# An audio block with attention and 16 experts on one core: order of half 0's and half 1's small work, and the matmuls of zeros

## The chip, the core and the metric

One core of a Trainium2 chip. The metric is the device time of one execution in microseconds (us), lower is better; several runs of the same program are compared by their median.

## What is computed

The input x is 64 clips of 125 frames of 16 features. Everything is float32. Cut to what matters:

```python
h = tok(x)            # patches of 16 frames, stride 8 -> 14 tokens per clip, 256 -> 64, LayerNorm, gamma, beta
h = h + attn(layernorm(h))   # 8 heads, sigmoid(8 * q.k) in place of softmax, relu(wv @ Wo)
h = h + ffn(layernorm(h))

def attn(x):          # per clip: qkt = q k^T; wv = sigmoid(qkt * 8) v; relu(wv @ Wo)
def ffn(x):           # 16 experts, 64 -> 128 -> 64
    logits = x @ gate_w + gate_b
    vals, idx = top_k(logits, 2); w = softmax(vals)
    expert_out = relu(x @ w1 + b1) @ w2 + b2     # for every expert
    y = x + sum of w * expert_out[idx]
    return layernorm(y) * gamma + beta
```

There are 896 tokens of width 64. The kernel computes all 16 experts for all tokens and weights them with a gate row that is zero for all but two.

## The kernel before, in words

The 896 tokens are 8 tiles of 112 (8 clips of 14); up to the attention's transposes a tile has 128 rows, 16 slots per clip. The first stages run by GROUPS of two tiles (0 to 3), the later ones by halves of four tiles (half 0 is tiles 0 to 3, half 1 is tiles 4 to 7). Each engine has its own program, written out by hand: a list of steps in a fixed order, in which each step waits on counting semaphores (pe_, act_, dve_, pool_ by the engine that raises them, ld_ by the load). An engine takes its steps strictly in that order, so the order of the list and the semaphores set all of the schedule. The steps by engine:

TensorE (from L705 on): keep_warm (L617, products of zeros that nobody reads); the product that scales the centring matrix (L756, needs gc of VectorE); the folded token weights wf (L761), the rows shift and shift2 (L763, L765); embed(i), L626, 8 records per group; fold_weights, L634, of query and key into a_w and of value and output into m_w (16 records each); features_first(i), L641, transposes of xd; queries(h, ps), L647; masks(h), L653; scores(h, ts), L661; attend(h), L674; project(h), L686; residual_base(h), L694; residual(h), L700, which raises pe_hc; features_first2(h), L707, transposes of the normalised tiles; gate_logits(h), L714; gates_first(h), L721, transposes of the gates; then the experts, layer1(k), L730, and layer2(k), L739, for 16 steps k of two experts each (steps 0 to 7 are half 0, 8 to 15 half 1); collect, L744 and L749, adds up for the last LayerNorm. A matmul of float32 is two records.

ScalarE: move_ steps copy from PSUM to SBUF (move_xff L286, move_t L291, move_y L302, move_o L307, move_xs2 L311, move_gT L320); first_squares, second_squares and final_squares (L259) give the sums of squares for the variances, sigmoids(h) L296, third_norm(h) L278 scales two of the four tiles, gate_shares(h) L315 the two softmax shares, hidden(k) L328 the relu of layer1. VectorE: embed_shift(i) L400 adds the shift and frees the group's bank, second_centred(i) L408 makes hc, second_norm(i) L418 makes xd, its own move_ steps (L443, L448, L452, L457), third_moments(h) (bn_stats L425, bn_aggr L428, L431), third_norm(h) L464, third_residual(h) L477, gates_start(h) (L485 to L496: logits, top 8, gap, index search and the one-hot rows), gates_end(h) L502 to L504, and gated(k) L509, which weights the output of layer2(k) by a gate row. GpSimd raises each variance to -0.5 (inverse_root, L232) in the order of the list ROOTS, and adds the parts into acc (L241).

What orders the work around the change: layer2(k) waits for gated(k - 3), layer1(k) for hidden(k - 2). gated(k) needs its gate row as a broadcast over the partitions: half h's gates are copied (move_gT), written to DRAM by the SP queue (L207), and read back by eight loads, in CHUNKS of 1, 1, 2 and 4 steps, two loads each (L212); SP starts them when the write has landed. The third LayerNorm of a half needs pe_hc, its moments or squares, one root, then third_norm on two engines, then features_first2. For half 1 the order on ScalarE is hidden(1), move_gT(0), hidden(2), third_norm(1), move_xs2(1), hidden(3), hidden(4), gate_shares(1).

## Time and profile before

| | |
|---|---|
| median of 3 runs | 80.79 us (80.60 to 80.86) |
| the profiled execution, its own time | 80.21 us |
| its span, first to last instruction | 78.4 us |
| TensorE, VectorE, ScalarE, GpSimd busy | 67.3, 38.5, 35.9, 23.9 us |
| granted TensorE clock, mean | 0.999 |

The span leaves out 1.8 us of the execution around the instructions. The profile's times are microseconds from the start of the span. A row of the timeline merges like instructions that follow one another on an engine (x4 is four of them); the bracket behind it is the idle time of the engine before it and who ended it. The chain is followed back from the last instruction, at each step to what released it. SPq is the queue that issues transfers.

### The profile page before, as it was taken

How to read it: one execution, taken by the hardware profiler on the slowest of the kernel's cores; microseconds unless marked ns; L12 is line 12 of the kernel's file. 1: busy time of each engine (PE TensorE's matmuls, PEld its weight loads, DVE VectorE, ACT ScalarE, POOL GpSimd, SP SyncE). 2: the span in 40 equal slices, each digit the busy share in tenths (PEclk: the TensorE clock that was granted, in tenths of full speed). 3: DMA queues.
4: the chain of work that ended last, by engine and by line, in shares of the span. 5: the costliest groups of instructions: out<-in, count | busy, mean ns of one | idle time of the engine just before them, and what ended most of it. 6: DMA issues, size and time to landing. Idle time of an engine off the chain costs nothing.

```text
span 78.4 us, 1741 instructions
## 1 busy us (share of the span) xinstructions
PE 67.3 (86%) x652; PEld 37.5 (48%) x652; DVE 38.5 (49%) x144; ACT 35.9 (46%) x102; POOL 23.9 (30%) x31
## 2 busy tenths in 40 slices
PE   5899999899799969999937980999999999999700
PEld 2199999446248735576303610433324462327700
DVE  0212268495274157966332443843633664976180
ACT  0620678383472143461755065259495609470200
POOL 2000157642000022000500000489755285565160
PEclk9999999999999999999999999999999999999999
DMA  0899930000000000000003679910589920020002
GB/s 0 175 357 341 414 142 0 0 0 8 0 0 8 4 8 0 0 4 0 0 15 84 193 218 212 217 26 15 167 231 260 229 54 0 0 59 0 0 0 59
DMA packets 4861, 6.86 MB, mean 87 GB/s; under 512 B 1491, under 2 KB 4211, under 8 KB 4854
## 3 DMA queue, kind: packets, MB, share of 16 engines
q1 hardware_dynamic: 4246, 6.02, 27.5%
q10 hardware_dynamic: 608, 0.74, 3.3%
q8 instruction: 5, 0.08, 0.4%
q14 instruction: 2, 0.02, 0.1%
HBM read 6.47 MB, written 0.29 MB: 86 GB/s over the span
## 4 chain that ended last, share of the span: by engine, by line
PE 80%; ACT 5%; DVE 4%; DMA 3%; POOL 2%; issue 2%; POOLq 1%; DVEq 0%; ACTq 0%
PE bank L730 18%; PE bank L739 17%; PE bank L626 7%; PE bank L647 5%; PE bank L686 4%; PE bank L749 3%; PE bank L617 3%; DMA norm<-in_norm_dram 3%; PE bank L634 2%; ACT h1e L328 2%; POOL rstd L232 2%; PE bank L714 2%; PE bank L661 2%; PE bank L694 2%; PE bank L744 2%
## 5 line engine op out<-in xcount | busy, mean ns | idle before, releaser
L328 ACT ACTIVATE h1e<-bank,rows 128x448 f32<-128x448 f32 x32 | 18.0, 633 | 16.3 <-PE bank L730 16.3
L232 POOL TENSOR_TENSOR rstd<-var,mhalf 128x2 f32<-128x2 f32 (+2 forms) x13 | 9.9, 770 | 33.6 <-DVE var L431 19.3
L241 POOL TENSOR_TENSOR acc<-acc,part 128x448 f32<-128x448 f32 x12 | 13.6, 1133 | 17.7 <-DVE part L509 16.8
L730 PE MATMUL bank<-xs,w_sb 64*128 64x448 f32 x64 | 15.3, 571 | 0.0
L739 PE MATMUL bank<-h1e,w_sb 128*64 128x448 f32 x64 | 14.1, 555 | 0.0
L509 DVE SCALAR_TENSOR_TENSOR part<-bank,rows,gbc 128x448 f32<-128x448 f32 (+1 forms) x15 | 9.6, 650 | 8.4 <-PE bank L739 7.5
L730 PEld LDWEIGHTS bank<-xs,w_sb 64*128 64x128 f32 x64 | 5.6, 185 | 6.4 <-ACT h1e L328 4.2
L739 PEld LDWEIGHTS bank<-h1e,w_sb 128*64 128x64 f32 x64 | 3.7, 135 | 8.4 <-ACT h1e L328 5.7
L617 PE MATMUL bank<-idle 128*128 128x512 bf16 x16 | 6.0, 458 | 0.9 <-POOL idle L222 0.9
L626 PE MATMUL bank<-wf,xT 128*128 128x130 f32 x32 | 5.8, 362 | 0.0
L626 PEld LDWEIGHTS bank<-wf,xT 128*128 128x128 f32 x32 | 5.6, 274 | 0.1
L425 DVE BATCH_NORM_STATS2 stats<-bank 112x6 f32<-112x64 f32 x14 | 2.2, 220 | 4.7 <-PE bank L749 2.8
L647 PE MATMUL bank<-xff,a_w 64*128 64x448 f32 x16 | 3.8, 571 | 0.8 <-DVE xff L443 0.8
L686 PEld LDWEIGHTS bank<-ysb,m_w 64*64 64x64 f32 x128 | 3.1, 133 | 1.0 <-issue 1.0
L686 PE MATMUL bank<-ysb,m_w 64*64 64x112 f32 x128 | 3.5, 259 | 0.0
L400 DVE TENSOR_TENSOR y<-bank,shift 128x260 f32<-128x260 f32 x4 | 1.7, 428 | 3.3 <-PE bank L626 3.3
L296 ACT ACTIVATE att<-bank 128x448 f32<-128x448 f32 x4 | 2.0, 540 | 2.9 <-PE bank L661 2.9
L448 DVE COPY tT<-bank 128x448 f32<-128x448 f32 x4 | 2.5, 620 | 1.3 <-PE bank L647 1.2
L452 DVE COPY ysb<-bank 128x448 f32<-128x448 f32 x5 | 2.8, 617 | 0.4 <-PE bank L674 0.4
L721 PE MATMUL bank<-const,g 112*16 112x112 f32 x8 | 1.1, 260 | 2.1 <-DVE g L504 2.1
L531 DVE SCALAR_TENSOR_TENSOR res<-dev,rstd,h1b 112x64 f32<-112x64 f32 x8 | 2.7, 390 | 0.1
L707 PE MATMUL bank<-const,twice 112*128 112x112 f32 x8 | 1.2, 273 | 1.8 <-ACT twice L278 1.8
(93 smaller groups left out, 83.0 us busy)
## 6 DMA issues: line engine op xcount, KB each, us to landing
gbc<-gates_dram SPq DMA_DIRECT2D x4, 448.0 KB, 6.3
w_sb<-in_w_dram SPq DMA_DIRECT2D x2, 512.0 KB, 6.1
gbc<-gates_dram SPq DMA_DIRECT2D x8, 112.0 KB, 2.9
gbc<-gates_dram SPq DMA_DIRECT2D x4, 224.0 KB, 3.9
qk_w<-in_qk_dram ACTq DMA_DIRECT2D x1, 384.0 KB, 4.2
vo_w<-in_vo_dram SPq DMA_DIRECT2D x1, 384.0 KB, 5.4
xT<-in_x_dram SPq DMA_DIRECT2D x2, 132.0 KB, 3.5
xT<-in_x_dram SPq DMA_DIRECT2D x1, 260.0 KB, 5.2
```

Source lines behind the costliest of these rows:

```text
L232: nc.gpsimd.tensor_tensor(rstd[r, n, at], var[r, n, at], mhalf[r, at], ALU.pow).then_inc(pool_rstd, 1)
L241: nc.gpsimd.tensor_tensor(acc[:, h, :], acc[:, h, :], part[:, k % 3, :], ALU.add).then_inc(pool_acc, 1)
L328: nc.scalar.activation(h1e[:, k % 3, i, :], bank[Z_BANK[k % 2][i]][:, 0:N], ACT.Relu, bias=b12T[:, 2 * p + i:2 * p + i + 1]).then_inc(act_ ...
L452: nc.vector.tensor_copy(ysb[:, h, q, :, :, :].rearrange("p a c w -> p (a c w)"), bank[Y_BANK[h][q]][:, 0:N]).then_inc(dve_ysb, 1)
L509: return nc.vector.scalar_tensor_tensor(out=part[:, k % 3, at] if p else acc[:, h, at], in0=bank[OUT_BANK[k % 3]][:, at], scalar=b12T[:, E ...
L531: last = nc.vector.scalar_tensor_tensor(out=res[:, t, :], in0=dev3[:, t, :], scalar=rstd[0:T, 3, t:t + 1], in1=h1b[:, t, :], op0=ALU.mult, ...
L617: mm(bank[bk][:, :], idle[:, :], idle[:, :].unsqueeze(1).broadcast_to([128, 4, 128]), start=True, stop=True)
L626: last = mm(embedded(i)[:, j, :], xT[:, at:at + ROW], wf[:, c, :], start=(c == 0), stop=(c == 1))
L647: mm(bank[T_BANK[h][p]][:, 0:N], a_w[r, p, :, :].rearrange("k i n -> k (i n)"), xff[r, h, :].rearrange("k (b s) -> k b s", s=SLOT)[:, :, 0:P],
L686: last = mm(bank[O_BANK[h][i]][tp * D:(tp + 1) * D, 0:T], m_w[r, a % HP, a // HP, :], ysb[r, h, :, tp, a, :], start=(a == 0), stop=(a == H ...
L730: mm(bank[Z_BANK[k % 2][i]][:, 0:N], w1_sb[r, p, :], xs2[r, h * N:(h + 1) * N], start=True, stop=True).then_inc(pe_z, 1)
L739: last = mm(bank[OUT_BANK[k % 3]][i * D:(i + 1) * D, 0:N], w2_sb[:, 2 * p + i, :], h1e[:, k % 3, i, :], start=True, stop=True)
```

## The change

The program's arithmetic for the result is the same; the third LayerNorm's variance of each half is now split: ScalarE takes sums of squares for its two tiles and VectorE moments for its two. Five instead of four products of zeros stand at the front, and the other places where keep_warm stood after it, eleven products in all, have none. On TensorE group 0's embedding stands ahead of shift2, the folds stand between the embeddings, scores(0) in two halves around group 2's transposes, residual(0) ahead of scores(1), layer1(0) ahead of gate_logits(0), layer1(3) ahead of gate_logits(1) and layer1(5) ahead of gates_first(1). ScalarE's casts of apart move behind the squares of group 3. third_norm(1) moves ahead of hidden(2), gate_shares(1) ahead of hidden(4), move_y(1, 0) ahead of move_xs2(0). VectorE's gates_start is cut in two: gates_pick has the index search, and gates_end(1) moves behind gated(0).

```diff
--- before.py
+++ after.py
@@ -150,9 +150,9 @@
...
                  (3, FINAL[2])]
-        SQUARES = [(0, GROUPS[0]), (0, GROUPS[1]), (1, GROUPS[0]), (0, GROUPS[2]), (1, GROUPS[1]), (0, GROUPS[3]),
-                   (1, GROUPS[2]), (1, GROUPS[3]), (3, FINAL[1])]
-        MOMENTS = [(2, tiles(0)), (2, tiles(1)), (3, FINAL[0]), (3, FINAL[2])]
+        SQUARES = [(0, GROUPS[0]), (0, GROUPS[1]), (1, GROUPS[0]), (1, GROUPS[1]), (0, GROUPS[2]), (0, GROUPS[3]),
+                   (1, GROUPS[2]), (1, GROUPS[3]), (2, tiles(0)[0::2]), (2, tiles(1)[0::2]), (3, FINAL[1])]
+        MOMENTS = [(2, tiles(0)[1::2]), (2, tiles(1)[1::2]), (3, FINAL[0]), (3, FINAL[2])]
 
...
@@ -224,10 +224,11 @@
...
             def inverse_root(n, ts):
-                if (n, ts) in SQUARES:
-                    pool.wait_ge(act_sq, SQUARES.index((n, ts)) + 1)
-                else:
-                    pool.wait_ge(dve_var, MOMENTS.index((n, ts)) + 1)
+                for part_ts in ((ts[0::2], ts[1::2]) if n == 2 else (ts,)):
+                    if (n, part_ts) in SQUARES:
+                        pool.wait_ge(act_sq, SQUARES.index((n, part_ts)) + 1)
+                    else:
+                        pool.wait_ge(dve_var, MOMENTS.index((n, part_ts)) + 1)
                 r, at = slice(0, ROW if n < 2 else T), slice(ts[0], ts[-1] + 1)
...
@@ -268,6 +269,10 @@
...
 
+            def third_squares(h):
+                act.wait_ge(pe_hc, h + 1)
+                square_sums(2, tiles(h)[0::2], lambda t: attended(h, 0)[:, t % TH // 2, 0:D + 1])
+
             def final_squares(n):
...
@@ -330,25 +335,25 @@
...
             nc.scalar.copy(wf[:, 1, :], bank[WF_BANK[1]][:, 0:WIDE]).then_inc(act_wf, 1)
-            act.wait_ge(ld_apart, 16)
-            nc.scalar.copy(apart_j[:, :], apart_raw[:, 0:128])
-            nc.scalar.copy(apart_i[:, :], apart_raw[:, 128:]).then_inc(act_apart, 1)
             first_squares(0)
             first_squares(1)
-            second_squares(0)
-            first_squares(2)
-            second_squares(1)
             act.wait_ge(pe_fold_qk, 1)
...
                            ).then_inc(act_a, 1)
-            first_squares(3)
+            second_squares(0)
+            second_squares(1)
+            first_squares(2)
             move_xff(0)
...
                            ).then_inc(act_m, 1)
+            first_squares(3)
+            act.wait_ge(ld_apart, 16)
+            nc.scalar.copy(apart_j[:, :], apart_raw[:, 0:128])
+            nc.scalar.copy(apart_i[:, :], apart_raw[:, 128:]).then_inc(act_apart, 1)
             second_squares(2)
+            move_t(0, 0)
             second_squares(3)
-            move_t(0, 0)
             move_t(0, 2)
...
@@ -357,22 +362,24 @@
...
             move_o(0)
+            third_squares(0)
             sigmoids(1)
             third_norm(0)
+            move_y(1, 0)
             move_xs2(0)
-            move_y(1, 0)
             act.wait_ge(ld_rows, 16)
...
             move_o(1)
+            third_squares(1)
             hidden(1)
             move_gT(0)
+            third_norm(1)
             hidden(2)
-            third_norm(1)
             move_xs2(1)
             hidden(3)
+            gate_shares(1)
             hidden(4)
-            gate_shares(1)
             for k in range(5, LAST + 1):
...
@@ -427,12 +434,12 @@
...
                 link(last)
-                at = slice(ts[0], ts[-1] + 1)
+                at = slice(ts[0], ts[-1] + 1, ts.step)
                 nc.vector.tensor_scalar(var[0:T, n, at], mv[:, n - 2, at, 1], EPS, None, ALU.add).then_inc(dve_var, 1)
...
                 dve.wait_ge(pe_hc, h + 1)
-                moments(2, tiles(h), lambda t: attended(h, t % 2)[:, t % TH // 2, 1:D + 1])
+                moments(2, tiles(h)[1::2], lambda t: attended(h, 1)[:, t % TH // 2, 1:D + 1])
 
...
@@ -492,6 +499,8 @@
...
                 link(last)
+
+            def gates_pick(h):
                 both = [T, TH, 2, E]
...
@@ -545,30 +554,30 @@
...
             nc.vector.tensor_copy(shift[:, D + 2:], bank[SHIFT_BANK][:, D + 2:WIDE]).then_inc(dve_shift, 1)
+            dve.wait_ge(dve_shift, 1)
+            embed_shift(0)
             dve.wait_ge(pe_shift2, 1)
             nc.vector.tensor_copy(shift2[:, :], bank[SHIFT2_BANK][:, 0:D + 1]).then_inc(dve_shift2, 1)
-            dve.wait_ge(dve_shift, 1)
-            embed_shift(0)
             embed_shift(1)
...
             second_centred(0)
-            embed_shift(2)
-            second_centred(1)
-            embed_shift(3)
-            second_norm(0)
             dve.wait_ge(pe_fold_qk, 1)
...
                                   ).then_inc(dve_a, 1)
+            second_centred(1)
+            embed_shift(2)
+            second_norm(0)
+            embed_shift(3)
             second_norm(1)
+            dve.wait_ge(pe_fold_vo, 1)
+            nc.vector.tensor_copy(m_w[:, :, 1, :], bank[FOLD_BANK[1][1]][:, 0:HP * D].rearrange("p (h n) -> p h n", n=D)
+                                  ).then_inc(dve_m, 1)
             move_xff(1)
...
             second_centred(3)
-            dve.wait_ge(pe_fold_vo, 1)
-            nc.vector.tensor_copy(m_w[:, :, 1, :], bank[FOLD_BANK[1][1]][:, 0:HP * D].rearrange("p (h n) -> p h n", n=D)
-                                  ).then_inc(dve_m, 1)
             move_t(0, 1)
+            move_t(0, 3)
             second_norm(2)
-            move_t(0, 3)
             second_norm(3)
...
@@ -584,14 +593,17 @@
...
             move_o(1)
+            gates_pick(0)
             gates_end(0)
...
             gates_start(1)
-            gates_end(1)
+            gates_pick(1)
             for k in range(LAST):
                 gated(k)
+                if k == 0:
+                    gates_end(1)
                 if k == 10:
...
@@ -723,6 +735,7 @@
...
                 h, p = STEPS[k]
+                pe.wait_ge(act_xs2, h + 1)
                 if k >= 2:
...
@@ -751,7 +764,7 @@
...
             pe.wait_ge(pool_idle, 1)
-            keep_warm(4, 7)
+            keep_warm(5, 7)
             pe.wait_ge(dve_gc, 1)
...
@@ -762,28 +775,26 @@
...
                stop=True).then_inc(pe_shift, 1)
+            pe.wait_ge(dve_wf, 1)
+            pe.wait_ge(act_wf, 1)
+            embed(0)
             mm(bank[SHIFT2_BANK][:, 0:D + 1], tokbe.broadcast_to([D, ROW]), centre_mean, start=True,
                stop=True).then_inc(pe_shift2, 1)
-            pe.wait_ge(dve_wf, 1)
-            pe.wait_ge(act_wf, 1)
-            for i in range(len(GROUPS)):
-                embed(i)
+            embed(1)
             pe.wait_ge(ld_qk, 16)
             fold_weights(qk_w, FOLD_BANK[0], pe_fold_qk)
+            embed(2)
+            embed(3)
             pe.wait_ge(ld_vo, 16)
...
             fold_weights(vo_w, FOLD_BANK[1], pe_fold_vo)
-            pe.wait_ge(dve_y, 1)
-            keep_warm(2, E_BANK[0])
             pe.wait_ge(ld_const, 16)
...
             features_first(0)
-            keep_warm(2, E_BANK[0])
             pe.wait_ge(dve_a, 1)
...
             pe.wait_ge(dve_y, 4)
-            keep_warm(1, E_BANK[0])
             pe.wait_ge(act_xff, 1)
...
@@ -791,12 +802,12 @@
...
             masks(0)
-            features_first(2)
             pe.wait_ge(act_t, 2)
             pe.wait_ge(dve_t, 2)
-            scores(0, range(TH))
+            scores(0, range(0, TH // 2))
+            features_first(2)
+            scores(0, range(TH // 2, TH))
             features_first(3)
-            keep_warm(1, T_BANK[0][0])
             pe.wait_ge(act_xff, 2)
...
@@ -807,21 +818,17 @@
...
             residual_base(0)
+            residual(0)
             pe.wait_ge(act_t, 4)
             pe.wait_ge(dve_t, 4)
-            scores(1, range(0, TH // 2))
-            residual(0)
-            scores(1, range(TH // 2, TH))
-            keep_warm(2, O_BANK[0][0])
+            scores(1, range(TH))
             attend(1)
-            keep_warm(1, SPARE)
             features_first2(0)
+            pe.wait_ge(ld_w1, 16)
             pe.wait_ge(dve_h1b, 2)
-            keep_warm(2, Z_BANK[0][1])
+            layer1(0)
             pe.wait_ge(ld_gw, 16)
             gate_logits(0)
-            pe.wait_ge(ld_w1, 16)
-            layer1(0)
             project(1)
...
@@ -833,12 +840,12 @@
...
             layer2(1)
+            layer1(3)
             gate_logits(1)
-            layer1(3)
             layer2(2)
             layer1(4)
+            layer1(5)
             gates_first(1)
-            layer1(5)
             layer2(3)
...
```

## Rows read from the trace of the kernel before

**Rows 1.** Busy time, share of the span and instructions by engine, from the page.

```profile
PE 67.3 (86%) x652; PEld 37.5 (48%) x652; DVE 38.5 (49%) x144; ACT 35.9 (46%) x102; POOL 23.9 (30%) x31
```

**Rows 2.** Chain that ended last, in order of time: start us, us, what.

```profile
6.08 5.70 PE bank L626 x32
...
13.72 0.54 PE bank L617 x2
...
15.16 0.44 DVE xff L443
...
15.73 1.77 PE bank L647 x8
...
18.51 1.07 PE bank L661 x62
...
20.55 1.02 PE bank L647 x4
```

**Rows 3.** Windows for the embeddings' line L626 on TensorE: stretch, length, busy (instructions), PEclk.

```profile
9.50:10.00 0.50, 0.50 (x4) 1.00 1.09 436
...
10.50:11.00 0.50, 0.50 (x7) 1.00 0.25 98
```

**Rows 4.** Timeline 0 to 20: start us, us, engine, line, operation, idle time before.

```profile
0.94 1.89 PE L617 MATMUL bank<-idle 128*128 128x512 bf16 x4 [0.94 <-POOL idle L222]
...
3.15 0.48 PE L756 MATMUL bank<-norm,gc 64*64 64x65 f32 x2 [0.33 <-DVE gc L540]
...
8.03 0.56 ACT L335 CAST apart_i<-apart_raw 3x448 fp32r<-3x448 f32 x1
...
9.43 0.70 POOL L232 TENSOR_TENSOR rstd<-var,mhalf 128x2 f32<-128x2 f32 x1 [8.51 <-ACT junk L259]
...
13.66 0.42 DVE L418 TENSOR_TENSOR xd<-hc,rstd 128x256 f32<-128x256 f32 x1 [0.37 <-POOL rstd L232]
...
16.98 1.06 ACT L291 COPY tT<-bank 128x448 f32<-128x448 f32 x2
```

**Rows 5.** Chain that ended last, later part.

```profile
27.61 0.64 DVE stats L425 x4
...
28.94 1.02 POOL rstd L232
...
30.66 0.60 PE bank L707 x4
...
31.97 0.83 PE bank L714 x7
...
33.74 1.69 PE bank L686 x64
...
40.01 1.14 ACT h1e L328 x2
...
41.15 0.52 ACT twice L278 x2
...
41.72 0.60 PE bank L707 x4
...
48.90 0.55 PE bank L721 x4
...
50.40 1.65 PE bank L739 x8
...
73.67 0.53 ACT junk L259 x4
```

**Rows 6.** Timeline 28 to 53, columns as in rows 4.

```profile
28.23 0.98 ACT L296 ACTIVATE att<-bank 128x448 f32<-128x448 f32 x2 [2.13 <-PE bank L661]
...
34.42 0.29 DVE L496 TENSOR_TENSOR one<-rows,at 112x128 f32<-112x128 f32 x1
...
39.23 0.33 SPq L207 DMA_DIRECT2D gates_dram<-gT  x1
...
52.74 0.69 DVE L509 SCALAR_TENSOR_TENSOR part<-bank,rows,gbc 128x448 f32<-128x448 f32 x1 [0.71 <-DMA gbc<-gates_dram]
```

## The prediction

> **What bounds the kernel now.** First the totals: TensorE is busy 86% of the span, 67.3 us, twice as long as any other engine [rows 1]. So ask of each edit what it does to the moment at which TensorE may go on. Then the chain in order of time shows where those moments are. Up to 13.72 us it is the embeddings (L626) and, behind them, the folded weights [rows 2]. From 50.40 it is layer1 and layer2 alternating at 1.65 to 1.7 us per pair of steps [rows 5], which the change does not touch. Between them lie 36.68 us: the matmuls of zeros (L617), copies on other engines that TensorE waits for, and two holes, before 41.72 (the normalised second half, L707) and before 48.90 (the gates' transposes, L721) [rows 5]. The forecast is the question of when the changed kernel reaches the point that now lies at 50.40.
>
> **The change, part by part.** I walk the new orders with durations of this trace, taking about 0.05 us from one engine's end to another's start.
>
> *Zeros in the front.* The four matmuls of zeros end at 2.83, and the next real one starts at 3.15, after its table gc [rows 4]. A fifth, at the pace of those four (0.43 us), ends near 3.2: between 0 and 0.1 us, I take 0.
>
> *Front order.* L626 starts at 6.08 because shift2's product runs first; ahead of it the group 0 embedding starts near 5.76. Total TensorE work up to 13.72 (where now the zeros start [rows 2]) is the same in another order, so I keep 13.72. What matters then is the side chain: half 0 no longer waits behind half 1's work. xd of group 1 stays at about 14.1 (now 13.66 to 14.08 [rows 4]), since the root before it, 0.70 us on GpSimd [rows 4], still follows squares, which follow hc(1). After 13.72 the zeros between the transposes are gone; the first two took 0.54 us on the chain [rows 2]. Transposes of group 0 run 13.72 to 13.95, those of group 1 14.12 to 14.35, and VectorE, after its m_w copy (0.42, as a record of that width takes [rows 4]), moves xff(1) at 14.52 to 14.94 where it now starts at 15.16 [rows 2]. Queries start at about 15.08 instead of 15.73: **0.65 gained**.
>
> *Queries to scores.* Scores start when ScalarE's two tT copies are there. ScalarE now issues, from 14.26: m_w (0.28), squares of group 3 (0.49), the two apart casts, moved here from 7.83 (0.56 for the larger [rows 4], with the small one issued 0.2 ahead 0.76), squares (0.49), tT, squares (0.49), tT (0.53 each, from 1.06 for two [rows 4]). That ends at 17.64 with 0.1 us of overlap between instructions (a pair of squares is four records, 0.53 us with its latency [rows 5]) and at 18.3 without it. So scores start between 17.7 and 18.35 (now 18.51 [rows 2]); I take 17.7, as the pairs of squares in this trace follow one another at 0.49. Group 2's transposes slip between two halves of the scores, group 3's behind, so xff(3) ends near 19.95 and queries(1) starts at 20.08 instead of 20.55: **0.47**.
>
> *To half 0's LayerNorm.* From there TensorE is fed up to the residual: project(0) at 23.6, and its 1.69 us (project(1)'s [rows 5]) end at 25.3. residual(0) now goes before all scores of half 1 and not between them, one half of scores (0.54, half of 1.07 [rows 2]) earlier: it ends near 26.55 (now 27.6, where the statistics start [rows 5]). The LayerNorm then has two tiles instead of four on VectorE; with four the root starts 1.33 us behind the first statistics; with two, half of the 0.64 for statistics goes and half as much again for the aggregates, which leaves 0.85 [rows 5]. ScalarE's two squares take 0.53, as in the tail [rows 5], beside them, while scores(1) still run. The root of four columns costs 1.02 [rows 5] as before; it is done at 28.5, and is no longer the last to arrive. Sigmoids(1), 0.98 us [rows 6], run 27.73 to 28.7, attend(1) to 29.7; the normalised tiles are there by 29.3. Features_first2(0) starts at 29.7 instead of 30.66: **0.95**. Its cover is attend; were that gone, ScalarE's third_norm behind the sigmoids would be next at 29.3.
>
> *Zeros and gate logits.* Transposes end at 30.3, the xs2 copy at 30.85; ScalarE does move_y(1, 0) before it, inside the transposes. layer1(0) starts at 30.9 with gate_logits behind it; both together take 1.77 as now (31.97 to 33.74 [rows 5]), and project(1) starts at 32.67 instead of 33.74: **1.07**.
>
> *Third norm 1.* VectorE takes the index search and comparison (gates_pick, about 1.0: it ends at 34.71 [rows 6], and gates_start before it near 33.7) behind move_o(1), adds gates_end (two records like the comparison's 0.29, with their waits 0.53), ends the gates at 36.2 and has two tiles' moments at 37.05; root to 38.1. ScalarE's third_norm(1) now stands before hidden(2), not behind it: it now waits for two hidden copies, until 40.01+1.14, and ends at 41.67 [rows 5], and would end at 38.8. TensorE itself reaches these transposes at about 38.94 (now 40.01 [rows 5], less 1.07). So the 1.71 us hole before 41.72 is filled: **2.78**. A quarter of a microsecond of delay on VectorE's path costs that much less.
>
> *Gates 1.* layer2(1), layer1(3), gate_logits(1), layer2(2), layer1(4), layer1(5) follow from 39.54 to 45.0. Gate logits are out at 42.2, the gap at 43.1, the shares (now ahead of hidden(4)) at 43.4; VectorE does the pick, then gated(0) (0.68), then gates_end (0.53) until 45.35. Transposes then start at 45.4, hence layer2(3), the present 50.40, at 45.95. The wait left is 0.4 us against 2.04 before 48.90, where in the kernel before the shares stand behind hidden(4). **Sum: 50.40 - 45.95 = 4.45 us, made of 2.4 for the eleven matmuls of zeros at 0.22 and 3.3 for the two holes, less 1.3 of waits that the zeros had covered and that now stand bare.** I round to 4.4.
>
> The steady part and the tail are taken unchanged. The sum is against the profiled execution, 80.21 us: 75.8. The median shown is 80.79, 0.58 higher, so the forecast on that scale is 80.79 - 4.4 = **76.4 us**.
>
> **What speaks against it: the clock.** Four matmuls of zeros take 1.89 us in the front [rows 4], 0.43 from one to the next, and two take 0.54 of the chain at 13.72 [rows 2]: the lower level, 1.2 GHz, and the higher one, 2.4. L626 starts 4 in half a microsecond at 9.5 and 7 at 10.5 [rows 3], while the column of the granted clock reads 1.00 in both; the pace is the better witness. Before the rise TensorE had been busy without a break since 4.1 us, where the products for wf begin. Later holes of 1.71 and 2.04 us did not bring it down [rows 5]. The Trainium skill, "TensorE: Matmul & The Clock Gate", Part 1, says that the throttled state is the default, that activity releases it and idleness brings it back. By that rule removing eleven fillers is a risk and adding one in the front may be a gain; both are rivals below.
>
> **Rivals.**
> *Gate loads become the bound.* Half 0's gates leave at 39.23 on SP, and gated(4) waits for their last load until 52.74 [rows 6]: 13.5 us for the round trip. With gT(0) 1.07 us earlier that is 51.65, while all else moves up 4.4. layer2(7), which needs gated(4)'s 0.69 us done at 52.4, is due at about 52.65: 0.2 to 0.3 us to spare. If the loads take 1 us longer, the gain falls to 3.6; together with the ScalarE crossing of 0.65 (scores at 18.35) it is 3.5: **77.3 us**. For: the margin is thin; against: the path is moved as a whole. The second half's gate write now leaves near 46.7, while the first half's loads still run; were it held until 51.7, its loads, 10.5 us in all as the first half's, would land near 62.4, still ahead of layer2(15).
>
> *The clock rises early.* If the closed gap at 2.83 makes it rise before the embeddings, 18 of the 32 records of L626 (6.08 to 10.05 at 0.22 each) lose half of it: 2.0 us: **74.4 us**. Against: the front held nearly unbroken work from 3.15 on and the clock still rose only at 10.
>
> *The clock stays low: slower.* Folds of 64 rows now stand between the embeddings, and gaps follow each transposition from 13.95 on. If the rise at 10 does not come and the clock stays at 1.2 GHz until queries(1) at 20, some 8.4 us of busy time there double, of which about 2 fill waits: 76.4 + 6 = **82.4 us**. It decides from the point where 4.4 us of full-speed work has been done at half speed, that is if the level is still low at about 19 us. Against: total work before 10 us is the same kind. A fall in 27.6 to 31, where 1.14 and 0.6 us of idleness stand without fillers, would cost 1 to 3 us and leave a gain of 1.5 to 3.4.
>
> *The change doesn't shorten the holes* (a late VectorE keeps L707 and L721 waiting): only the fillers and the order of the scores count, 1.5 to 2 us: 79.
>
> **Chances.** Forecast 0.50, with its own range of 75.8 to 77.0; gate loads or ScalarE's crossing, 0.20; early clock, 0.14; clock partly lost, gain still left, 0.06; holes stay, 0.03; slower, 0.06; nothing, 0.01. The range that leaves out at most 2 in 10 goes from the early clock to the gate loads with 0.5 us for their unknown ends: 74.2 to 77.9. A measurement of this kernel tells apart 0.3%, 0.24 us. Faster by more: 0.92; within: 0.02; slower: 0.06.
>
> **What would show it.** L626 starting near 5.8 and ending its group 0 a third of a microsecond early; L647 at 15.1, the scores at 17.7, L674 for half 1 at 28.7, L707 at 29.7 and 38.9, L721 at 45.4, the first layer2 pair at 46.0. Wrong would be: a clock pace that changes at another time than 10, L509 waiting for the gates' DMA with TensorE idle behind it, or L707 still released by ScalarE after 40.

## The result, and the profile after

Median of the four executions of the changed kernel 75.11 us, of the kernel before 80.81 us. The ratio is 0.9147 (95% interval 0.9104 to 0.919), which is 73.9 us against 80.81. The changed kernel's executions lie far apart (76.18, 73.72, 79.54 and 74.04 us); the ratio rests on the two shortest, and the profile is of the one at 76.18. That the others differ by the moment at which TensorE's clock rises is worked out below, not seen in them. The forecast was 76.4 us, its range 74.2 to 77.9. In 22 executions of the changed kernel, these four and 18 more below, five took 73.67 to 74.47 us, seven 76.18 to 76.93 and ten 77.36 to 80.98: 73.9 us is what its short executions take, and not the usual one.

The chain that ended last, in the profile of the changed kernel (start, length, what). Its lines are renumbered: L629 are the products of zeros, L638 the embeddings, L781 shift2, L646 the folds, L719 the third norm's transposes, L733 the gates', L743 and L752 layer1 and layer2.

```profile
5.79 2.04 PE bank L638 x8
7.84 0.62 PE bank L781 x2
8.46 2.03 PE bank L638 x8
10.48 1.04 PE bank L646 x16
11.52 1.99 PE bank L638 x16
13.51 1.04 PE bank L646 x16
...
15.60 0.48 ACT junk L260 x4
...
18.59 0.62 PE bank L673 x32
...
21.09 1.02 PE bank L659 x4
...
28.52 0.99 ACT att L301 x2
...
31.81 1.00 PE bank L743 x4
...
39.72 0.53 PE bank L719 x4
...
45.86 0.55 PE bank L733 x4
46.41 1.65 PE bank L752 x8
```

What to see, from the end. The first pair of layer2 after the gates starts at 46.41 where it started at 50.40 [rows 5]: 3.99 us earlier. From there to the end of the span it is 28.0 us in both. The second half's transposes (39.72, now 41.72 [rows 5]) and the gates' (45.86, now 48.90) have closed up to the work ahead of them. But the front has grown: the last fold ends at 14.55, where the kernel before was at 13.72 [rows 2]. The stretch in between, from the folds' end to that pair, is the best measure of the changed orders, since it does not depend on when the clock rises in the front: 36.68 us before, 31.86 now, 32.23 by the forecast. Three more profiles of the changed kernel have 31.85, 32.30 and 32.56 (below).

### The profile page after: what moved, and what is told of

The parts are those of the page before. It is cut to its first block, busy times and chain, and to the rows that moved or that the text cites. A ratio compares the mean times of both kernels' runs of the same rounds, so it can differ in the third digit from the quotient of the medians.

```text
span 74.4 us, 1738 instructions
## 1 busy us (share of the span) xinstructions
PE 65.3 (88%) x642; PEld 37.3 (50%) x642; DVE 37.6 (51%) x136; ACT 36.6 (49%) x110; POOL 24.0 (32%) x31
## 4 chain that ended last, share of the span: by engine, by line
PE 80%; ACT 8%; DVE 5%; issue 1%; POOL 1%; POOLq 1%; DVEq 0%
PE bank L752 17%; PE bank L743 17%; PE bank L638 8%; PE bank L698 5%; PE bank L629 4%; PE bank L762 4%; PE bank L673 3%; PE bank L646 3%; PE bank L686 3%; ACT junk L260 3%; PE bank L659 3%; PE bank L726 2%; PE bank L706 2%; PE bank L757 2%; PE bank L774 2%; PE bank L653 2%
## 5 line engine op out<-in xcount | busy, mean ns | idle before, releaser
L242 POOL TENSOR_TENSOR acc<-acc,part 128x448 f32<-128x448 f32 x12 | 13.6, 1136 | 14.4 <-DVE part L518 13.7
L743 PE MATMUL bank<-xs,w_sb 64*128 64x448 f32 x64 | 14.7, 568 | 0.7 <-ACT xs L316 0.7
L752 PE MATMUL bank<-h1e,w_sb 128*64 128x448 f32 x64 | 14.1, 555 | 0.0
L518 DVE SCALAR_TENSOR_TENSOR part<-bank,rows,gbc 128x448 f32<-128x448 f32 (+1 forms) x15 | 9.4, 649 | 8.3 <-PE bank L752 6.3
L743 PEld LDWEIGHTS bank<-xs,w_sb 64*128 64x128 f32 x64 | 5.4, 185 | 8.2 <-issue 8.0
L752 PEld LDWEIGHTS bank<-h1e,w_sb 128*64 128x64 f32 x64 | 3.7, 135 | 7.3 <-ACT h1e L333 5.7
L638 PE MATMUL bank<-wf,xT 128*128 128x130 f32 x32 | 6.2, 362 | 0.0
L638 PEld LDWEIGHTS bank<-wf,xT 128*128 128x128 f32 x32 | 5.5, 260 | 0.4 <-issue 0.2
L260 ACT ACTIVATE junk<-y 128x65 f32<-128x65 f32 x8 | 2.0, 251 | 4.7 <-DVE y L407 4.7
L260 ACT ACTIVATE junk<-bank 112x65 f32<-112x65 f32 x6 | 1.3, 222 | 5.4 <-PE bank L762 3.6
L629 PE MATMUL bank<-idle 128*128 128x512 bf16 x6 | 2.9, 626 | 0.9 <-POOL idle L222 0.9
L432 DVE BATCH_NORM_STATS2 stats<-bank 112x6 f32<-112x64 f32 x10 | 1.7, 221 | 3.1 <-PE bank L762 2.1
L686 PE MATMUL bank<-att,xd 32*64 32x224 f32 x64 | 2.0, 360 | 1.1 <-ACT att L301 1.1
```

Source lines behind the costliest of these rows:

```text
L242: nc.gpsimd.tensor_tensor(acc[:, h, :], acc[:, h, :], part[:, k % 3, :], ALU.add).then_inc(pool_acc, 1)
L260: last = nc.scalar.activation(junk[r, n % 3, t, :], src(t), ACT.Square, scale=float(D) ** -0.5, accum_out=var[r, n, t:t + 1])
L518: return nc.vector.scalar_tensor_tensor(out=part[:, k % 3, at] if p else acc[:, h, at], in0=bank[OUT_BANK[k % 3]][:, at], scalar=b12T[:, E ...
L629: mm(bank[bk][:, :], idle[:, :], idle[:, :].unsqueeze(1).broadcast_to([128, 4, 128]), start=True, stop=True)
L638: last = mm(embedded(i)[:, j, :], xT[:, at:at + ROW], wf[:, c, :], start=(c == 0), stop=(c == 1))
L686: last = mm(bank[Y_BANK[h][q]][i * D:(i + 1) * D, tp * H * W:(tp + 1) * H * W], xd[r, h * TH + t, 0, :], att[r, h, t, :, :], start=True, s ...
```

## The experiments

Every run was also timed in several executions, since the clock makes one execution a poor witness. The times below are all of them, the first is the profiled one.

**Four products of zeros instead of five.**

```diff
-            keep_warm(5, 7)
+            keep_warm(4, 7)
```


> The changed kernel with four products of zeros in the front instead of five, nothing else. Theory A (the fifth product, by filling TensorE's idle time around 2.8 to 3.2 us, lets the clock rise earlier in some executions, and these are the ones at 73.7 to 74.0 us): the fast executions go, the shortest is near 76 us, ratio to the kernel before about 0.94. Theory B (the moment of the rise varies by itself, the product has no part in it): the spread stays as with five, shortest near 73.8 us, ratio 0.91 to 0.92.

Measured: 79.76, 85.36, 85.62, 76.26, 77.75, 76.75 us; ratio 0.947 (0.941 to 0.954). Nothing below 76.2. The chain in its profile:

```profile
8.39 2.03 PE bank L638 x8
10.42 1.90 PE bank L646 x16
12.32 3.60 PE bank L638 x16
15.92 1.04 PE bank L646 x16
...
48.80 1.65 PE bank L752 x8
```

In the changed kernel's profile the query folds (L646 x16) took 1.04 us and the last 16 embedding records 1.99; here 1.90 and 3.60: TensorE still runs at 1.2 GHz there, and reaches 2.4 only near 15.9. The 2.4 us are all of the difference between the folds' ends (14.55 and 16.96). Behind them, 16.96 to 48.80 is 31.84 us, as in the changed kernel; another 1.09 us is a wait of TensorE near 56, which is explained with the repeated changed kernel below. In line with theory A, but six executions are few.

**Five products in the kernel before.** The same edit, from 4 to 5, there.

> The kernel before with five products of zeros in the front, nothing else. Theory A: executions 2 us shorter appear, near 78.5 to 79 us. Theory B: no change, 80.6 to 80.9 us, ratio 1.00 (0.997 to 1.003). The lower bound of the harm: 0.1 us for the product's end behind gc.

Measured: 85.24, 80.93, 85.12, 83.8, 80.61, 83.07 us; ratio 1.000 (0.995 to 1.005). Theory A's executions at 78.5 did not come. What came was something that the prediction, from one execution, had read as not happening. Windows of all engines from its profile, the column behind POOL is the granted clock:

```profile
38.00:41.00 3.00, 1.56 (x8) 0.30 (x4) 0.82 (x3) 2.22 (x6) 0.64 (x1) 1.00 0.04 10
41.00:43.00 2.00, 1.68 (x11) 0.83 (x11) 0.48 (x2) 0.80 (x3) 0.00 (x0) 1.00 0.29 106
43.00:47.00 4.00, 4.00 (x16) 1.60 (x15) 1.68 (x15) 1.16 (x2) 0.00 (x0) 0.54 0.66 201
47.00:50.00 3.00, 2.15 (x6) 0.51 (x4) 0.00 (x0) 0.81 (x2) 0.00 (x0) 0.50 1.02 237
```

After the first hole (TensorE busy 1.56 of 3 us) the granted clock reads 0.54 from 43 to 47, and 0.50 after; the second hole, 2.09 us before 51.24, comes when it is already low. With six products in the kernel before (below) the profile has a fall behind either hole: TensorE waits 1.76 us until 42.00 and the column reads 0.54 from 44 to 47, it waits 2.08 us until 50.82 and the column, back at 0.89, reads 0.68 from 50 to 53. So in some executions the clock does fall behind the holes of the kernel before. Beside the experiments the kernel before was run 45 more times on four chips: 23 at 80.25 to 81.2 us, 22 at 83.07 to 85.21 us.

**The changed kernel with the later products of zeros put back.**

```diff
+            pe.wait_ge(dve_y, 1)
+            keep_warm(2, E_BANK[0])
             pe.wait_ge(ld_const, 16)
...
             features_first(0)
+            keep_warm(2, E_BANK[0])
...
+            keep_warm(1, E_BANK[0])
             pe.wait_ge(act_xff, 1)
...
             features_first(3)
+            keep_warm(1, T_BANK[0][0])
...
             scores(1, range(TH))
+            keep_warm(2, O_BANK[0][0])
             attend(1)
+            keep_warm(1, SPARE)
             features_first2(0)
...
             pe.wait_ge(dve_h1b, 2)
+            keep_warm(2, Z_BANK[0][1])
```


> The changed kernel with the eleven later products of zeros put back where they stood between the same steps. Theory C (the executions of 76.2 and 79.5 us come from a clock that rises late or falls again once these products are missing): the spread narrows to under 1 us, the longest execution below 76.5 us, and the shortest is 0.5 to 1.5 us above that of the changed kernel, as some products lie on the path. Theory D (the products are pure cost, the spread comes from the front): all executions are 1 to 2.4 us longer and the spread of 5 us stays.

Measured: 79.25, 77.22, 79.15, 81.65, 80.0, 79.86 us. The spread is 4.4 us, so theory C falls: those products do not steady the clock. From the folds' end (16.84, a late rise) to the pair (49.37) it takes 32.53 us, 0.67 more than without them. Of this 0.65 lies ahead of the first layer1, where all the products stand: 17.91 us from the folds' end, against 17.26 in all four profiles of the changed kernel. So in the changed order 0.65 of their 2.4 us lies on the path; the rest stands where TensorE would wait anyway.

**The front's order of the kernel before, with the rest changed.** On TensorE shift2 and all four embeddings ahead of both folds, on ScalarE and VectorE the old lists up to the first queries:

```diff
+            mm(bank[SHIFT2_BANK][:, 0:D + 1], tokbe.broadcast_to([D, ROW]), centre_mean, start=True,
+               stop=True).then_inc(pe_shift2, 1)
             pe.wait_ge(dve_wf, 1)
             pe.wait_ge(act_wf, 1)
-            embed(0)
...
+            for i in range(len(GROUPS)):
+                embed(i)
             pe.wait_ge(ld_qk, 16)
             fold_weights(qk_w, FOLD_BANK[0], pe_fold_qk)
```


> The changed kernel with the front's order of the kernel before on TensorE, ScalarE and VectorE up to the first queries (embeddings unbroken, apart's casts first, squares and copies as before), without the later products of zeros and with five in the front. The forecast's step for the front (0.65 us at the first queries, all of it from the missing products): as long as the changed kernel within 0.3 us. If breaking up the embeddings costs, as the changed profile suggests (16 records of L638 take 2.04 us each eight, against 1.65 for the second eight of the kernel before): 0.5 to 0.9 us shorter. If the new front is what gives the early clock: 1 to 2 us longer in the fast executions.

Measured: 75.68, 76.99, 81.84, 78.88, 75.81, 78.69 us; ratio 0.938 (0.934 to 0.942).

```profile
6.12 3.78 PE bank L638 x16
...
18.06 0.62 PE bank L673 x32
...
45.88 1.66 PE bank L752 x8
```

Sixteen unbroken embedding records take 3.78 us; in the changed kernel the same sixteen, with shift2 between, take from 5.79 to 10.48, 4.7 us. Scores start at 18.06 instead of 18.59 and the pair at 45.88 instead of 46.41. Against a changed kernel's profile with nearly the same clock (below, scores at 18.35) it is 0.3. Where the clock rises near 10, the new front order gains nothing and costs 0.3 to 0.5 us. The long executions are of another kind, though: at 76.99, 81.84, 78.88 and 78.69 us the mean granted clock is 0.89 to 0.96, so the clock fell in them, while in the ten longest of the changed kernel it is 0.98 to 1.00.

**The changed kernel again, three times**, each on the chip of other variants. No edit.

> The changed kernel as it is, beside its variants. Theory A (the fifth product lets the clock rise early in part of the executions): some executions at 73.7 to 74.1 us, as when it was first timed, while the variant with four products had none below 76.2 us in six; the profile of such a one has the first embedding's eight records (2.04 us each eight at the lower level) at about 1.0 us. Theory B (chance alone): the shortest is 76 us here too.

> The changed kernel once more, to catch an execution of about 73.8 us in the profile. If the early rise explains it, its first eight records of L638 take near 1.13 us, as in the profile with six products, instead of 2.04, and the first layer1 starts near 29.2 us instead of 31.81. If something else does (a transfer, another engine), the front is as in the first profile and the difference lies behind 31.8 us.

> The changed kernel, unchanged. 4 of 16 executions so far were at 73.7 to 74.2 us. If one is profiled: first eight records of L638 at 1.1 us instead of 2.04, first layer1 near 29.2 us.

Measured: 76.66, 76.43, 79.02, 79.77, 80.98, 73.67; then 80.03, 76.56, 80.04, 78.81, 78.47, 74.24; then 76.67, 78.78, 74.47, 76.55, 76.93, 77.36. With the first four, 5 of 22 executions are at 73.67 to 74.47, and the profiled ones were never among them. What each execution's front looked like is known for the four profiled. The longest of them, at 80.03 us:

```profile
10.51 1.90 PE bank L646 x16
12.41 3.76 PE bank L638 x16
16.18 1.67 PE bank L646 x16
...
49.69 1.65 PE bank L752 x8
...
56.89 1.72 PE bank L752 x8
```

Even the first part of the value folds is at the lower level (1.67 us for 16 instead of 1.04). The folds end at 17.84, 3.29 us later than in the first profile, and the span is 3.8 longer; from there to the pair it takes 31.85 us. The other 0.5 is a wait of TensorE (0.48 us) before 56.89, where layer2(7) needs gated(4). The chain names ScalarE's hidden copy, which ends at 56.86, but VectorE's row is as late:

```profile
56.06 2.69 DVE L518 SCALAR_TENSOR_TENSOR part<-bank,rows,gbc 128x448 f32<-128x448 f32 x4 [4.06 <-issue]
```

gated(4) starts at 56.06, takes 0.69 and TensorE starts 0.14 later, at 56.89; the same 0.14 stands behind gated steps in three profiles whose chains do name VectorE (third LayerNorm not split, eight products, none). The SP queue's next load waits for half 1's gate write, which stands in the queue behind half 0's last gate load, and it is issued at 56.16. So half 0's last gate load is the likely cause, 13.8 us behind its gate write at 42.28; in the first profile it was 12.9 us (38.99 to gated(4) at 51.91), and TensorE did not wait. The profile with four products has the same rows, with 14.4 us and a wait of 1.09.

This long execution is a late rise; the front4 and after_filled profiles show the same. In changed_again the stretch from the folds' end to the pair takes 32.56, which the first gate load explains: VectorE's records there,

```profile
44.09 0.29 DVE L505 TENSOR_TENSOR one<-rows,at 112x128 f32<-112x128 f32 x1
45.12 0.68 DVE L518 SCALAR_TENSOR_TENSOR acc<-bank,rows,gbc 128x448 f32<-128x448 f32 x1 [0.74 <-DMA gbc<-gates_dram]
45.72 0.28 DVE L511 TENSOR_TENSOR one<-one,share 112x128 f32<-112x128 f32 x1
```

show gated(0) (L518) held 0.74 us by the first load of half 0's gates, with gates_end(1) (L511), and so TensorE's transposes, behind it. In changed_fourth (76.67 us) the same wait is 0.48 us and the stretch 32.30.

**Six products in the front.**

```diff
-            keep_warm(5, 7)
+            keep_warm(6, 7)
```


> Six products of zeros in the front instead of five. One more costs at most 0.43 us, 0.35 of it behind gc. Theory A, if it is the length of unbroken work from 0.94 us on that counts: early executions become more frequent, at about 74.2 us. Theory E (the point in time of the rise is set by something that the front's work does not shift, the fifth product only closed the gap): as frequent as with five, and 0.3 us longer, 74.1 to 74.4 us.

Measured: 74.49, 74.5, 80.63, 76.81, 79.91, 74.06 us; ratio 0.922 (0.919 to 0.926). Here the profile caught a short one:

```profile
4.61 0.64 PE bank L774 x4
...
5.65 1.13 PE bank L638 x8
...
7.15 1.09 PE bank L638 x8
8.24 1.04 PE bank L646 x16
...
11.26 1.04 PE bank L646 x16
...
16.34 0.62 PE bank L673 x32
...
29.56 1.00 PE bank L743 x4
...
44.57 1.65 PE bank L752 x8
```

The wf products are read at 0.64 us where they took 1.16, the eight embedding records at 1.13 instead of 2.04: the level is 2.4 GHz before the embeddings. The folds end at 12.30, 2.25 us ahead of the changed profile, and layer1 starts at 29.56, again 2.25 ahead. An estimate for five products from it: 74.49 us, less 0.42 for the later end of the zeros (the next product starts at 3.68, in the changed profile at 3.26), less 0.41 for the gate load's wait (32.27 us from the folds' end to the pair against 31.86), is 73.66; the shortest executions with five took 73.67, 73.72 and 74.04.

**Six products in the kernel before**, the same edit there.

> The kernel before with six products of zeros in the front instead of four. If the products alone bring the early rise, half of the executions are near 78.3 to 78.9 us. If it takes the changed order of the front as well, none is below 80.4 us.

Measured: 83.71, 84.61, 84.01, 78.44, 81.59, 83.7 us. One execution is 1.8 us below the shortest that the kernel before showed with four (80.21). By its time this is an early rise, though it was not profiled. So the products alone can bring it; the changed order is not needed for it.

**Six products and the front's order of the kernel before.**

> The changed kernel with the front's order of the kernel before and six products of zeros. With the early rise in some executions and the unbroken embeddings (16 records in 3.78 us against 2.04 + 0.62 + 2.03): 73.3 to 74.0 us for the shortest. If the early rise needs the changed order of the front: shortest near 75.8 us, as with five.

Measured: 79.52, 76.04, 80.36, 75.94, 76.4, 76.58 us; ratio 0.945 (0.940 to 0.949). No execution below 75.9, so this combination is no better version. In its profile the rise does come early (all 32 embedding records end 3.82 us after their start, at 9.55) and is lost again: the page's row of the granted clock, one digit for 1.94 us, reads 0.5 from 15.5 to 25. That front is done by 11.5 and TensorE then waits for xd, so the holes are larger there; that they caused the fall is not shown.

```profile
PEclk9999999855555999999999999999999999999996
```

**ScalarE's late order undone.**

```diff
-            third_norm(1)
             hidden(2)
+            third_norm(1)
             move_xs2(1)
             hidden(3)
-            gate_shares(1)
             hidden(4)
+            gate_shares(1)
```


> The changed kernel with ScalarE's third_norm(1) behind hidden(2) and gate_shares(1) behind hidden(4) again, as in the kernel before. By the forecast these two moves fill the holes before the second features_first2 and the second gates_first: from the first layer1 to the first pair of layer2 it takes 1.5 to 3 us more than in the changed kernel (14.60 us from 31.81 to 46.41). Rival (the other orders already fill the holes): within 0.3 us.

Measured: 78.83, 76.33, 78.99, 81.33 us.

```profile
31.79 1.00 PE bank L743 x4
...
39.75 1.14 ACT h1e L333 x2
40.89 0.53 ACT twice L283 x2
...
41.46 0.60 PE bank L719 x4
...
48.48 0.55 PE bank L733 x4
49.03 1.66 PE bank L752 x8
```

Both holes are back: L719 waits for the hidden copies and the scaling behind them until 41.46, the gates' transposes until 48.48. From the first layer1 to the pair it takes 17.24 instead of 14.60: 2.64 us for two lines moved, more than half of the 4.82 us by which the changed orders shortened the way from the folds' end to the pair. What each of the two is worth alone was not tried.

**The third LayerNorm not split.**

```diff
-            third_squares(0)
...
-                moments(2, tiles(h)[1::2], lambda t: attended(h, 1)[:, t % TH // 2, 1:D + 1])
+                moments(2, tiles(h), lambda t: attended(h, t % 2)[:, t % TH // 2, 1:D + 1])
```


> The changed kernel with all four tiles' moments of the third LayerNorm on VectorE, none on ScalarE. By the forecast the root for half 0 is covered by the sigmoids and attend either way, so the first features_first2 does not move; for half 1 the four moments take 0.5 us more, of which the changed kernel can hide about 0.1: 0.3 to 0.5 us longer from the first layer1 to the first pair of layer2 (14.60 us now). Rival (a longer wait on VectorE passes on to the gates too): 0.8 us or more.

Measured: 77.02, 75.92, 76.53, 77.04 us. Folds' end to layer1 17.32 us (changed kernel 17.26): half 0 does not need the split. Layer1 to the pair 14.91 us, 0.31 more than in the first changed profile; but gated(0) waited 0.35 us for the first gate load here too. In the repeated changed kernel waits of 0.48 and 0.74 made 15.04 and 15.30, so the 0.31 is the load's. By the timeline the second half's transposes start 7.84 us behind the first layer1 here (39.42 and 31.58) as in the changed kernel (39.65 and 31.81), so up to there the split moved nothing on TensorE; a smaller effect on the gates would be hidden by the load's wait. This execution also has the later wait for gated(4):

```profile
53.05 0.69 DVE part L516
...
53.87 1.72 PE bank L750 x8
```

TensorE waited 0.67 us there.

**Gates' end ahead of the first gated step, six products.**

```diff
             gates_pick(1)
+            gates_end(1)
             for k in range(LAST):
                 gated(k)
-                if k == 0:
-                    gates_end(1)
```


> The changed kernel with six products in the front and gates_end(1) ahead of gated(0) on VectorE, so that the gates of half 1 don't wait for the first gate load of half 0. If that load is the wait that sets gates_first(1) (gated(0) starts at 45.12 after the load in one profile, at 44.66 in another), the stretch from the first layer1 to the first pair of layer2 falls from 14.60 to 15.30 us to about 14.0, and the shortest execution from 74.06 to about 73.5 us. Rival (the loads are late anyway and the wait comes back at gated(4)): same time, TensorE waits at layer2(7) instead.

Measured: 73.64, 79.59, 74.42, 74.16, 77.67, 79.61 us; ratio 0.918 (0.912 to 0.924).

```profile
5.59 1.13 PE bank L637 x8
...
11.20 1.04 PE bank L645 x16
...
29.50 1.00 PE bank L742 x4
...
41.40 1.71 PE bank L742 x8
43.10 0.48 PE bank L732 x4
...
43.64 1.72 PE bank L751 x8
```

From layer1 to the pair 14.14 us against 15.01 in front6: TensorE no longer waits anywhere in it. In this execution the wait did not come back at TensorE later. The profiled execution is 0.85 us below front6's, the shortest 0.42.

**Eight products, and none**, both with gates_end(1) ahead of gated(0). Edits: keep_warm(8, 7); and both keep_warm calls of the front taken out.

> Eight products of zeros in the front and gates_end(1) ahead of gated(0). The eight end 3 x 0.43 us after the five, near 4.5 us, so the work behind them starts about 1.2 us later than with five. Theory A (length of unbroken work counts): the clock rises before the embeddings in most or all of six executions, the times lie within 1 us of each other near 74.4 to 75 us. Chance: as with six, half of them above 76 us.

> No products of zeros in the front at all (neither the five nor the one behind the scaling), and gates_end(1) ahead of gated(0). Theory A: no early rise; the shortest is at least 75.8 us, and late rises (near 16 us in the span, as in two profiles) are more frequent, so most executions are at 78 us or more. Chance: some executions at 73.3 to 74.5 us.

Measured with eight: 75.36, 80.83, 75.58, 76.53, 80.84, 80.42 us; ratio 0.942 (0.930 to 0.954). With none: 77.41, 79.0, 77.94, 85.62, 77.47, 85.53 us; ratio 0.962 (0.954 to 0.971). With eight the profile's embeddings are at 1.13 us for eight records again; with none they took 2.04. Both profiles have 14.14 us from layer1 to the pair, as with six. But here the rival of the last run came true in part: behind the pair TensorE waited 0.32 and 0.68 us (eight) and 0.27 and 1.31 us (none) for gated steps that VectorE started late; the larger waits are at layer2(7), for gated(4), 14.1 and 14.7 us behind the gate write. Early rises by the number of products, over the variants of the changed order that were made for this question and inferred from the time wherever no profile shows one: none in 12 with four or none; 5 of 22 with five; 6 of 12 with six; 2 or 3 of 6 with eight. Six against four or none is clear; five against four or none is not, since none in 12 would come up about once in ten if both were alike. The counts leave out the variants with other edits, such as the front's old order with six (none of six by its times, though its profile has an early rise that is lost again). No number tried makes the early rise certain, and two more than six cost 0.56 us at the folds' end (12.80 against 12.24).

## Why the prediction was wrong, by its steps

**Clock: the step that failed.** The forecast took the rise at 10 us as the case and gave the early rise 0.14. What the runs showed in its place is a rise before the embeddings, 2.25 us shorter at the folds' end, and it is the likely account of the two executions of the ratio, 2.1 and 2.5 us below the profiled one: no other gain of that size was found in any profile, and the two profiles with six products show it. It was not seen in a profile with exactly five, so for the measured pair it is an inference. The mechanism was on the list ("the clock rises early", 74.4 us), its argument against it, that nearly unbroken work from 3.15 on had not raised the clock, failed. Its price was mis-sized as well: 2.0 us from 18 records; the profile shows 2.25 at the folds' end, since the wf products and the first folds or shift2 are faster too. And 74.2 as the range's end left no room for it. The other clock rival, a level that stays low for longer, had 0.06 for "slower" and 0.06 for a part of the gain; a late rise was seen in one of the four profiles, at a price of 3.3 us, and ten of 22 executions took 77.36 us or more.

**The number for the rise at 10: near, in part by luck.** Where the clock rises near 10 the time is 76.2 to 76.7 us, by the forecast 76.4. The front came 0.83 us late and the stretch behind it 0.37 short, and 0.58 of the 76.4 was added to go from the profiled execution to the median.

**Front order: wrong by 0.83 us.** "Total TensorE work up to 13.72 is the same in another order" is refuted: the first sixteen embedding records take 4.07 us in two blocks where they take 3.78 unbroken, shift2 between them 0.62 instead of 0.32, both folds 2.08 in two blocks instead of 1.93, and the folds end at 14.55. The new front is no gain at this clock.

**Queries and scores: right in size.** Counted from the folds' end, queries were forecast at +1.36 and came at +1.34, scores at +3.98 and came at +4.04. The crossing of ScalarE's copies without overlap did not occur.

**Half 0's LayerNorm, gate logits, third norm 1, gates 1.** layer1 at 31.81 (forecast 30.9), L719 at 39.72 (38.94), L733 at 45.86 (45.4), the pair at 46.41 (45.95): 0.91, 0.78, 0.46 and 0.46 late, so half of the lateness was made up again behind layer1. The stretch was sized 32.23 and took 31.86, 4.82 us less than before. The two moves on ScalarE carry 2.64 of that, as the experiment shows; the forecast had 3.3 for the two holes. The products of zeros were booked at 2.4 us less 1.3 for waits that they had covered, 1.1 in all, and were 0.65. The remaining 1.5 us, from residual(0) and layer1 moved up and others, were not taken apart. The split of the third norm gained nothing that its experiment could show.

**Gate loads: a rival that comes true in some executions.** The forecast feared gated(4), with 0.2 to 0.3 us to spare; in the first profile the spare was 0.39 (gated(4) ends at 52.60, TensorE could start at 52.74 and did at 53.13). Half 0's loads took 12.8 to 14.7 us from the gate write to gated(4), and TensorE waited for it by 0.48 us in one of the changed kernel's four profiles and by 0.67 to 1.31 us in four variants. The first load of the half, which the forecast did not weigh, bound as well: 0.48 and 0.74 us at gated(0) in two of the four profiles, because gates_end(1) had been put behind it.

**The fall of the clock that was ruled out.** "Later holes of 1.71 and 2.04 us did not bring it down" was read from one execution. In other executions of the kernel before the clock fell behind them. The Trainium skill, "TensorE: Matmul & The Clock Gate", Part 1, has idleness bringing the lower state back; the window with 0.54 agrees. With its holes closed, none of the changed kernel's four profiles shows a fall ahead of the tail; how many of its long executions are late rises is known only for the one that was profiled.

## What to carry to other kernels

Move what feeds the bound engine's next step ahead of bulk work on the helper that makes it: two lines on ScalarE were worth 2.6 us together. Before trusting that a clock level holds, look at several executions; one profile shows one position of the rise, and a front that ends near it is worth 2 us either way. Work put ahead of a critical step must not itself wait for a transfer. Where two engines are ready within 0.1 us of each other, the chain names one of them: look at the other's rows too.

## What the runs showed of the hardware

The rise of TensorE's clock was seen before 5 us, near 10, near 16 and near 17 in executions of nearly the same front, while the granted clock's column read 1.00 in all of them; only the durations of a repeated instruction tell. The column did show the falls.

The second half's gate write took 1.55 us in the kernel before. In the changed kernel, where it is issued while the first half's loads still run, the SP queue shows

```profile
47.30 0.33 SPq L207 DMA_DIRECT2D gates_dram<-gT  x1
52.04 2.39 SPq L212 DMA_DIRECT2D gbc<-gates_dram  x4
```

4.7 us from its issue to the first load behind it. The Trainium skill, "DMA: Bandwidth & Descriptors", Queues, rings and completion order, has descriptors consumed in ring order and the semaphore's increment landing behind the earlier writes; the trace agrees, as the first load behind the write is issued at 52.04, 0.13 us after gated(4), which needs half 0's last load, has started at 51.91. TensorE did not wait for this write. The forecast had allowed for it ("were it held until 51.7").
